# Loops written out, divisors and normalising cut into pieces, and the first normalising moved to VectorE

**Profiler page.** How to read it: one execution, slowest core, us unless ns; L and a number is a source line. 1 busy time by engine, 2 the same in 40 slices (tenths; PEclk the granted TensorE clock), 3 DMA queues, 4 the chain that set the end, 5 groups by cost and what they waited for, 6 DMA issues and landing times.

```text
span 982.7 us, 18319 instructions
## 1 busy us (share of the span) xinstructions
PE 849.1 (86%) x5621; PEld 326.1 (33%) x5621; DVE 744.4 (76%) x849; ACT 689.5 (70%) x1491; POOL 442.3 (45%) x634
## 2 busy tenths in 40 slices
PE   1764979999999899999889899999899899999671
PEld 1551311111233334344334334343333334333111
DVE  7968789999877787777667688787677687877016
ACT  2131248888888788888668688888688688888670
POOL 4444656764344535334615335344635245346310
PEclk9765579999999999999989899999999999999785
DMA  8126534222252624242332524243333523230773
GB/s 282 63 68 197 102 88 133 87 76 63 67 151 68 176 90 130 70 137 84 98 99 81 172 69 129 68 133 90 88 108 99 159 73 113 68 115 10 97 118 107
DMA packets 69761, 103.87 MB, mean 106 GB/s; under 512 B 12655, under 2 KB 47599, under 8 KB 69535
## 3 DMA queue, kind: packets, MB, share of 16 engines
q0 software_dynamic: 22944, 55.77, 20.6%
q1 hardware_dynamic: 43914, 45.03, 15.9%
q10 hardware_dynamic: 2804, 1.85, 0.8%
HBM read 75.30 MB, written 31.02 MB: 108 GB/s over the span
## 4 chain that ended last, share of the span: by engine, by line
issue 36%; POOL 24%; PE 15%; DMA 10%; DVE 9%; SPq 2%; ACT 2%; POOLq 1%; ACTq 0%; DVEq 0%
POOL shared L1533 6%; PE bank L671 6%; DMA shared<-weight_rows,weight_row 5%; PE bank L717 5%; POOL y_rows L1545 4%; POOL shared L1542 3%; DMA y_rows<-shared 2%; POOL VS L1503 2%; PE bank L706 2%; SPq L493 1%; DVE row_max L1318 1%; ACT shared L1059 1%; POOL max_parts L1514 1%; DMA attn_sums<-sums 1%; POOL XP L1568 1%
## 5 line engine op out<-in xcount | busy, mean ns | idle before, releaser
L1318 DVE TENSOR_REDUCE row_max<-bank 128x1 f32<-128x1024 f32 x512 | 614.2, 1220 | 157.1 <-PE bank L671 147.8
L1059 ACT ACTIVATE shared<-bank 128x512 f32<-128x512 f32 x1024 | 541.9, 611 | 108.0 <-PE bank L706 97.0
L671 PE MATMUL bank<-KS,QS 48*128 48x512 bf16 x1024 | 309.5, 398 | 37.2 <-DVE row_max L1318 24.0
L706 PE MATMUL bank<-QS,KS 51*128 51x512 bf16 x1024 | 324.5, 393 | 16.4 <-DMA QS<-max_parts 7.4
L717 PE MATMUL bank<-shared,VS 128*32 128x512 f32 x2048 | 280.5, 620 | 0.7 <-ACT shared L1059 0.7
L671 PEld LDWEIGHTS bank<-KS,QS 48*128 48x128 bf16 x1024 | 62.0, 95 | 311.9 <-DVE row_max L1318 149.0
L1503 POOL COPY VS<-V 128x32 f32<-128x32 f32 x128 | 25.1, 211 | 242.2 <-PE bank L717 242.1
L706 PEld LDWEIGHTS bank<-QS,KS 51*128 51x128 bf16 x1024 | 71.8, 94 | 92.4 <-ACT shared L1059 68.5
L1040 ACT ACTIVATE shared<-bank,shared 128x128 f32<-128x128 f32 x288 | 82.3, 368 | 22.0 <-PE bank L742 22.0
L742 PE MATMUL bank<-shared 128*128 128x128 f32 x576 | 86.5, 295 | 5.7 <-DMA shared<-weight_rows,weight_row 5.7
L1533 POOL DMA_INDIRECT shared<-weight_rows,weight_row x72 | 69.6, 967 | 44.2 <-DMA shared<-weight_rows,weight_row 29.2
(11 more groups left out here) (206 smaller groups left out, 526.8 us busy)
## 6 DMA issues: line engine op xcount, KB each, us to landing
slot_rows<-shared SPq DMA_DIRECT2D x1, 4644.0 KB, 14.5
shared<-slot_rows SPq DMA_DIRECT2D x24, 193.5 KB
attn_sums<-sums SPq DMA_DIRECT2D x128, 32.0 KB
X<-y_rows POOLq DMA_DIRECT2D x2, 2048.0 KB, 19.9
q_parts_rows<-parts SPq DMA_DIRECT2D x24, 128.0 KB, 2.4
QS<-max_parts SPq DMA_DIRECT2D x192, 2.0 KB
work<-attn_sums SPq DMA_DIRECT2D x6, 512.0 KB, 5.9
KS<-k_parts_rows SPq DMA_DIRECT2D x31, 96.0 KB
```

What stands on the lines that cost most here:

```text
L671: last = mm(bank[:, 2 * (i % 2) + c, :], QS[rows, q:q + P], KS[rows, k:k + CH], start=True, stop=True)
L706: mm(logits_bank(t, u, wide, steps), KS[rows, k:k + P], QS[rows, q:q + CH], start=True, stop=True).then_inc(tile_ready, 1)
L1059: nc.scalar.activation(probs[:, t % 2, u, :], logits_bank(t, u, wide, steps), ACT.Exp).then_inc(tile_out, 1)
L1318: v_.tensor_reduce(row_max[:, half, n:n + 1], two_banks(2 * (i % 2)), AX_X, ALU.max).then_inc(item_read, 1)
```

**Timings so far.**

| what | before |
|---|---|
| time, median of 3 runs | 984.7 us (981.15 to 988.2) |
| time of the profiled execution | 984.52 us |
| its span | 982.7 us |
| granted TensorE clock, mean | 0.917 |
| busy PE / DVE / ACT / POOL | 86% / 76% / 70% / 45% |
| first row maximum reduced (DVE) | 87.64 us |
| DVE's reductions of row maxima (L1318), in all | 614.2 us, 1220 ns each |
| PE waiting for those reductions, 300 to 950 us | 11.1 us, longest 2.8 us |

**Task.**

```python
# x: (4, 1024, 128); 16 heads of 8; 8 experts of width 512, top 2
xn = (x - mean(x)) / sqrt(var(x) + 1e-5)
# attention branch
a = xn + pos_encoding(yellow)
Q, K, V = heads(a @ Wq.T + bq), heads(a @ Wk.T + bk), heads(a @ Wv.T + bv)
P = softmax(Q @ K^T / sqrt(8) * (1 + .1*red + .05*blue + .15*yellow))
a = a + (P @ V) @ Wo.T + bo
attn = (a - mean(a)) / sqrt(var(a) + eps(blue)) * gamma(red, yellow) + beta
# mixture of experts
probs = softmax(xn @ gate_w + gate_b);  top 2 experts of each token
ffn = sum over the two experts e of  relu(xn @ w1[e] + b1[e]) @ w2[e] + b2[e]
out = x + attn + ffn
```

**Patch.** Four things. (1) The loops over windows are written out, so counts are constants in place of registers. (2) The eight reciprocals of a batch begin four items later and come every third item; POOL's inverse roots and the four passes of its normalising are put between other work of the window pair, where they stood in one block. (3) The first layer norm of batches 1 and 2 goes from POOL to DVE, between the splits of batch 0. (4) POOL's split of batch 1 goes behind the wait for the slots, and ACT issues the loads of the first unit ahead of the third turned tokens and the exponentials of the gate.

```diff
@@ class Chain: turn, end_turns and the register base are removed @@
     def settle(self):
-        self.eng.wait_ge(self.sem, self.base + self.n)
+        self.eng.wait_ge(self.sem, self.n)
...
@@ TensorE @@
-                    with pe.Fori(0, B - 2) as b:
+                    for b in range(B - 2):
                         for i in range(2 * RING):
                             pair(TAIL(b) + i, (1 + i) % (2 * RING), steps=FFN_STEPS, after=FFN_STEPS, i=(TAIL(0) + i - FFN_FIRST) % 4,
                                  tail_of=b if i == 1 else None)
...
@@ ScalarE @@
                     take_tokens(2)
-                    take_tokens(3)
-                    act.wait_ge(prob_in, 1)
-                    nc.scalar.activation(gate(2), gate(1), ACT.Exp).then_inc(prob_exp, 1)
-                    act.wait_ge(b2_turned, 1)
-                    nc.scalar.copy(b2_rows[:], bank[0:E, 7, 0:D]).then_inc(b2_ready, 1)
-
                     act.wait_ge(q_stored, NC * PARTS_STORES)
                     act.wait_ge(k_stored, PARTS_STORES)
                     for i in range(PARTS):
...
                             act.dma_start(QS[rows, c * HALF:(c + 1) * HALF], q).then_inc(unit_in, 16)
+                    take_tokens(3)
+                    act.wait_ge(prob_in, 1)
+                    nc.scalar.activation(gate(2), gate(1), ACT.Exp).then_inc(prob_exp, 1)
+                    act.wait_ge(b2_turned, 1)
+                    nc.scalar.copy(b2_rows[:], bank[0:E, 7, 0:D]).then_inc(b2_ready, 1)
...
-                        nc.scalar.copy(sums[:, bass.ds(w & 1, 1), :].rearrange("p o q -> p (o q)"),
+                        nc.scalar.copy(sums[:, w % 2, :],
                                        bank[:, 6, :]).then_inc(sums_out, 1)
...
-                    with act.Fori(0, B - 2) as b:
+                    for b in range(B - 2):
...
@@ VectorE @@
                     split(0, q32, q_read, q_parts)
+                    normalise(1)
                     split(1, k32, k_read, k_parts)
                     take_v(0)
+                    normalise(2)
                     normalise(3)
...
-                    FIRST_DIVISORS, NEXT_DIVISORS, LAST_DIVISORS = {11: 0, 15: 1}, {3: 2, 7: 3, 11: 4, 15: 5}, {3: 6, 7: 7}
+                    FIRST_DIVISORS, NEXT_DIVISORS, LAST_DIVISORS = {15: 0}, {2: 1, 5: 2, 8: 3, 11: 4, 14: 5}, {2: 6, 5: 7}
...
-                    with dve.Fori(1, first_of(0) - 1) as n:
+                    for n in range(1, first_of(0) - 1):
                         half_units(n)
-                    with dve.Fori(0, B - 2) as b:
-                        ch.turn(b, 2 * NT)
+                    for b in range(B - 2):
                         half_units(first_of(b) - 1, sums_of=b)
                         half_units(first_of(b), last_sums_of=b)
                         half_units(first_of(b) + 1, rows_of=b)
                         half_units(first_of(b) + 2)
-                        ch.end_turns(B - 2)
...
@@ GpSimd @@
-                    def normalise(b):
-
-                        ch.link(tt(y, y, over_channels(mean_var2[:, :, 0]), ALU.subtract))
-                        ch.link(tt(y, y, over_channels(r8[:]), ALU.mult))
-                        ch.link(tt(y, y, over_rows(gam_row), ALU.mult))
-                        pool.wait_ge(beta_added, b + 1)
-                        xt = batch_of(X, b)
-                        tt(xt, y, xt, ALU.add).then_inc(result_ready, 1)
+                    def normalise(b, piece):
+
+                        if piece == 0:
+                            ch.link(tt(y, y, over_channels(mean_var2[:, :, 0]), ALU.subtract))
+                        elif piece == 1:
+                            ch.link(tt(y, y, over_channels(r8[:]), ALU.mult))
+                        elif piece == 2:
+                            ch.link(tt(y, y, over_rows(gam_row), ALU.mult))
+                        else:
+                            pool.wait_ge(beta_added, b + 1)
+                            xt = batch_of(X, b)
+                            tt(xt, y, xt, ALU.add).then_inc(result_ready, 1)
...
                         ffn(2 * u, 0)
+                        if end_of is not None:
+                            inverse_roots(end_of)
+                            normalise(end_of, 0)
                         ffn(2 * u, 1)
+                        if end_of is not None:
+                            normalise(end_of, 1)
...
                         ffn(2 * u + 1, 0)
                         if end_of is not None:
-                            inverse_roots(end_of)
-                            normalise(end_of)
+                            normalise(end_of, 2)
                         for t in range(2, STEPS):
                             stage_v(u + 1, t)
                             if t == 4:
                                 ffn(2 * u + 1, 1)
+                                if end_of is not None:
+                                    normalise(end_of, 3)
...
-                    normalise_tokens(1)
-                    normalise_tokens(2)
                     add_positions(1)
                     add_positions(2)
                     add_positions(3)
                     for t in range(STEPS):
                         stage_v(0, t)
-                    split(1)
+
                     pool.wait_ge(slots_ready, 1)
                     pool.wait_ge(fill_stored, 16)
+                    split(1)
                     rows_of(0)
```

More of the change, by code:

```diff
@@ L67, in __init__ @@
     def __init__(self, eng, sem):
-        self.eng, self.sem, self.n, self.base, self.outer = eng, sem, 0, 0, []
+        self.eng, self.sem, self.n = eng, sem, 0
     def done(self, ins):
@@ L79, in link @@
         self.settle()
[L81 to L89, removed]
 def row(vec, n=P):
@@ L288, in first_tile @@
         def first_tile(w):
[L289 to L292, removed]
+            return (w * (STEPS * U) + len(TURN_STEPS) * (w >= FFN_FIRST)
+                    + FFN_TILES * min(max(w - FFN_FIRST, 0), FFN_WINDOWS))
         def logits_tile(t, u, steps):
@@ L781, in last_product @@
                                 product(w, t - 1, steps)
-                            elif not (isinstance(w, int) and w == 0):
+                            elif w:
                                 product(w - 1, STEPS - 1, after)
@@ L1047, in take_results @@
                         act.wait_ge(tile_ready, first_tile(w) + (n + 1))
-                        if not isinstance(w, int) or w >= FFN_FIRST + 2:
+                        if w >= FFN_FIRST + 2:
                             act.wait_ge(y_placed, block_of(w - 2, k) * 16 + 16)
@@ L1060, in exponentials @@
                                                      ACT.Exp).then_inc(tile_out, 1)
-                                if t == 0 and u == U - 1 and not (isinstance(w, int) and w == 0):
+                                if t == 0 and u == U - 1 and w:
                                     take_sums(w - 1)
@@ L1468, in _ @@
                     nc.gpsimd.tensor_copy(count_row[:], counting[:]).then_inc(counted, 1)
[L1470 to L1478, removed]
                     def add_positions(b):
```

**Forecast.** The prologue's chain of waits through DVE's routing and the windows, where TensorE works nearly without a break, set the end. Gains of 7 + 7 + 2 + 1 = 17 us off 984.7 gave 968 us, 957 to 980 in 8 of 10 cases.

**Effect.** Change in run time: -2.7%.

The new kernel takes 959.58 us (median of 4 runs, 956.59 to 959.91) against 986.19 us for the kernel before on the same chip (median of 4, 981.15 to 988.2): a ratio of 0.9731, 95% interval 0.9687 to 0.9775. The profiled execution spans 957.6 us against 982.7.

A forecast was written before the change was run, and what follows sets the result against it.

The forecast's parts named there:

- Weights, 2 us forecast: In the windows, normalising in pieces lets POOL load weights sooner; 2 us counted of TensorE's 5.7 us wait for them.
- Loops, 1 us forecast: In the windows, writing the loops out gains only 1 us, as TensorE hardly waits and its rate seems no lower.
- Reciprocals, 7 us forecast: In the windows, reciprocals four items later find the softmax sums landed; 7 us gained, from DVE's 9.2 us wait.
- Prologue, 7 us forecast as a gain: Before the windows, POOL's split behind the slots cuts five DVE passes from 9.4 to 2.2 us; maxima some 7 us earlier.
- the moved normalisings: In the prologue, two normalisings cost DVE about 5 us, given back by batch 0's splits without POOL contention; counted nothing.
- beside reductions: In the prologue, POOL's split of batch 1, put behind the slots, then runs beside reductions; no cost counted.
- The way to the other side: Instruction fetch stalls TensorE 1 us in each of 16 windows, prologue's gain lost: about 994 us; slower had chance 0.04.

**Why the prediction was right, and where it was not.**

The forecast was 968 us with a range of 957 to 980; 959.6 us came out. The direction and the range held, but of the four terms two were mis-sized and one had the wrong sign. The windows won 31.6 us where 10 were forecast, and the prologue lost 7.8 where 7 were to be won; that the sum came into the range is in good part luck.

**The main cause.** The new kernel is faster because in windows 8 to 25 (counted from 0, each cut at ScalarE's copy of its softmax sums) TensorE no longer stands still for long, and its clock no longer falls. Before, TensorE waited eight times for DVE (0.4 to 2.8 us), twice for weights (2.7 and 3.0) and once where its loop jumps back (2.4), and there were five stretches at 1.2 GHz, 3.4 to 10.2 us long, between 480 and 780 us; after the change TensorE's longest wait there is 1.1 us and the granted clock is 2.4 GHz from 155 to 885 us. Those windows shrank by 31.6 us. Putting back one part alone cost 11.0 us there (POOL's normalising in one block), 8.1 us (the reciprocals' old places) and 12.8 us (the loops): 31.9 us together, so the three parts account for the gain and hardly overlap.

**What a wait costs.** With one part put back, waits of 2.88, 3.28, 3.27, 5.37 and 3.09 us lengthened their windows by 5.22, 5.79, 5.48, 7.30 and 4.66 us: 1.6 to 2.5 us more than the wait, and behind each the clock was at half for 3.4 to 6.8 us. Waits of 1.09 and 1.04 us lengthened theirs by 1.36 and 1.31, with the clock unchanged. The prediction counted waits at their own length or less. A long wait is not the only thing that went ahead of a fall: in the kernel before, the longest stretch at half clock (10.2 us) began at 557.5 us, behind waits of 1.38 and 0.44 us in the 3.5 us before, and 1.3 us ahead of the wait of 2.4 us at the loop's jump. The Trainium skill, "TensorE: Matmul & The Clock Gate", section "HAM oscillation — how this bites in real kernels", reckons the extra cost as half of the throttled time; as an estimate that is 1.7 us for 3.4 us and 3.4 us for 6.8. The windows with 3.4 us at half clock lost 1.6 to 2.5 us beyond the wait, those with 6.8 us only 1.9 and 2.2, so the trace agrees roughly for the short stretches and not for the long ones.

**Weights, 2 us forecast, 11 measured.** The step was "of the 5.7 us that TensorE waits for them I count 2 us". The pieces took away all of the wait, and with it the half clock behind; with the block put back two waits of 2.88 and 3.28 us cost 11.0 us. The block had kept POOL for 12.4 us in a stretch in which TensorE was due the next weights.

**Loops, 1 us forecast, 13 measured.** The step was that TensorE "hardly waits in them and its rate seems no lower". The rate is indeed the same but for 0.1 us a window. What it missed is the jump back after the first turn, where with the loops alone put back DVE was idle for 6.6 us, ScalarE for 5.2 and TensorE for 3.1. The trace of the kernel before had it as 4.4 us of DVE's idle time put down to "issue", 3.9 us of it in one place. That it is the fetch of the instructions at the jump isn't isolated by a run, though instruction packets stand in all three gaps in the trace; the Trainium skill, "Runtime: NRT & Kernel Launch", section "Instruction fetch mechanics", says that a taken branch to code outside the pages held makes the engine wait for a fetch. The traces agree in place: at the turns of DVE's short first loop no gap over 1.5 us is put down to issue.

**Reciprocals, 7 us forecast, 8 measured.** The step held: four items later the sums have landed, and DVE's 9.2 us of waiting for them fell to 0. That the size came out is partly luck: with the old places put back TensorE's own waits were 5.4 us (1.09, 1.04 and 3.27), and 2.2 us of the 8.1 came behind the last of them, at half clock, which the forecast did not count.

**Prologue, 7 us forecast as a gain, 7.8 us lost.** The contention was read rightly: with POOL's split out of the way DVE's five routing passes took 2.2 us and not 9.4. The routing began 1.5 us later, where the forecast counted nothing for the moved normalisings (what delayed it was not tried), so the first row maximum was 5.7 us earlier. The step that failed is that the split then runs "beside reductions" at no cost. SyncE issues in order, and in its list the store of the split's parts stands ahead of copies of the experts' weights that keep it issuing for 24 to 28 us. In the kernel before, the first maxima were ready at 121.6 us and their load went out at once, since the copies had ended at 111.2. In the new kernel the store went out 7.7 us later and the copies with it: the maxima were ready at 112.6 us, but their load waited until 121.8 and took 13.1 us to issue in place of 5.5. So the store of batch 2's parts behind it was 7.8 us later than before (134.95 against 127.18), and ScalarE, which needs their buffer, let TensorE wait 16.1 us ahead of the first window. With the split alone put back that wait was gone, the mark of window 0 came at 163.8 us as in the kernel before, and the kernel took 948.4 us. With the split left late and the copies moved behind the two transfers the wait was gone too, and a wait of 12.2 us appeared at the next transfer behind the copies (954.6 us). So the loss comes from the two together: the late split puts the copies late, and the copies stand in SyncE's list ahead of transfers that TensorE's path needs.

**The way to the other side.** Named was that code written out stalls TensorE by 1 us in each of 16 windows, with the prologue's gain lost to later splits: about 994 us. (With the other terms kept as forecast, the weights' 2 us too, that sum is 992.) The second half came true; the first did not: the new windows with experts' work take 25.03 us, those of the loops 25.11.

Of the 1.3 us won behind window 25 each of the three parts, put back alone, gave 0.8 to 1.3 us back, so they don't add up there. Not tried: the share of ScalarE's earlier loads and of the normalising on DVE in the prologue.

**What to carry to other kernels.**

Where TensorE is the bound, look for its few long waits in the list of its waits, not for their share, and read the granted clock behind each: here eleven waits of 19 us in all (five of them 2.4 to 3.0 us) went with a gain of 32 us, and with one part put back the clock was at half behind each wait of 2.9 us and more. Before an operation is moved later on one engine, find who waits for its result in an in-order list, and what stands behind that wait: the time that a queue needs to issue counts too (13.1 us in place of 5.5 for one small load here). And a loop that looks free by its rate may still pay where it jumps back.

**What the runs showed of the hardware.**

- DVE beside POOL, in the kernel before and with the split put back: while POOL worked through 128x1024 float32 splits of 2.1 to 2.3 us each, a DVE pass with two tensor inputs (128x256) took 1.77 to 2.25 us in place of 0.43, but a reduction with one input between them took 0.42 as ever. The Trainium skill, "SBUF — State Buffer", section "SBUF: two separate sides", has it that a DVE operation with two inputs there and a POOL operation that reads there hold the port they share for a whole instruction, the other one waiting; the trace agrees, one DVE pass to one POOL pass (1.77 to 2.25 us against 2.1 to 2.3).
- Issue time on SyncE: the four copies of 512 KB from memory to memory kept SyncE for 17.4 to 19.8 us in all runs shown, and six row loads of 2 KB behind such copies took 13.1 and 14.7 us to issue, against 4.0 to 5.5 us elsewhere.
- The jump back of the long loops: 3.9 and 6.6 us without work on DVE, 5.7 and 5.2 us on ScalarE, 2.4 and 3.1 us on TensorE, in the kernel before and with the loops alone put back.
